# A dense stage of sixteen steps, reordered: one inverse-root per batch, filler matmuls moved, quantiser ahead of evacuation

## The edit

In the loop of the dense stage:

- PE: `logits_and_rows` issues two filler matmuls into bank 7 before it waits for the squares, instead of four into its own pair after that wait; `rank` has one filler instead of three. `dense_down` of a step is issued one turn of the loop sooner.
- ACT: `floor_h` comes before `evac_x1` and `relu` instead of behind them; the exponential of the second routing weight comes at the even turns.
- DVE: `variance` runs once a batch on four columns; `clip_h` follows the new order; the rows of `affine` and of the next step's `gain` stand between the first, dependent operations of `route`; semaphores count rows instead of steps; `yl` has four buffers instead of two.
- POOL: one `power` a batch on four columns, placed behind the first scatter of the batch before; scatters are released row by row.

```diff
@@ -151,7 +151,7 @@
         assert a7[0] <= 8 * EW
         hT1 = carve(small, a, [2, 256])
         sqj = carve(small, a, [2, H], BF16)
-        yl = carve(small, a, [2, 2, EC])
+        yl = [carve(small, a, [2, EC]) for _ in range(2)]
         ssq = carve(small, a, [2, 2])
         vpe = carve(small, a, [2, 2])
         rstd = carve(small, a, [2, 2])
@@ -396,7 +398,7 @@
             def load_l1(b):
                 if b < 3:
                     first_stage_done()
-                w.wait_ge("aff", 2 * b - 4)
+                w.wait_ge("aff", 4 * b - 8)
                 v = e.value_load(ids[0:1, 8 + b:9 + b], min_val=0, max_val=9)
                 r, s = b % 3, S[f"par{b % 3}"]
                 e.dma_start(W1S[:, r:r + 1, 0:P], W1[bass.ds(v, 1)].rearrange("a p k -> p a k")).then_inc(s, 16)
@@ -595,7 +597,7 @@
                 w.wait_ge("pos", b)
                 w.wait_ge("xb", XB_UN)
                 if b < last:
-                    keep_busy(3, 6)
+                    keep_busy(1, 6)
                 w.wait_ge("oh", b + 1)
                 for t in range(5):
                     o = 9 * t if t < 4 else 64
@@ -606,11 +608,13 @@
             def logits_and_rows(s):
                 b = s // 2
+                w.wait_ge("relu", s)
+                if s:
+                    keep_busy(2, 7)
                 w.wait_ge("sq", s - 1)
                 w.wait_ge("rg", RG_ALL)
                 w.wait_ge("const", POOL_TG)
                 w.wait_ge("xb", XB_UN)
-                keep_busy(4 if s else 6, 2 + 2 * (s % 2))
                 w.wait_ge("x1T", s + 1)
                 for t in range(2):
                     for k in range(2):
@@ -810,16 +814,14 @@
             across(KX + 2)
             keep_busy(18, 0)
-            for i in range(1, 17):
-                if i == 2:
-                    dense_down(1)
-                if i >= 2:
-                    logits_and_rows(i - 2)
-                    adapter_in(i - 2)
-                if i <= ST and i != 2:
-                    dense_down(i - 1)
-                if i >= 2:
-                    adapter_out(i - 2)
+            dense_down(0)
+            dense_down(1)
+            for i in range(2, 17):
+                logits_and_rows(i - 2)
+                adapter_in(i - 2)
+                if i < ST:
+                    dense_down(i)
+                adapter_out(i - 2)
                 if i >= 5 and i % 2 == 1:
                     rank((i - 5) // 2)
             logits_and_rows(ST - 1)
@@ -887,11 +889,11 @@
             def squares(s):
                 r = s % 2
-                w.wait_ge("g", s + 1)
-                w.wait_ge("vpe", s - 1)
+                w.wait_ge("g", 2 * s + 2)
+                w.wait_ge("vpe", s // 2)
                 w.wait_ge("sq", s)
                 for t in range(2):
-                    m = e.activation(halves(sqj[:, t, :]), psC(s, t), ACT.Square, bias=yl[:, r, t, E:EC], accum_out=ssq[:, r, t:t + 1])
+                    m = e.activation(halves(sqj[:, t, :]), psC(s, t), ACT.Square, bias=yl[s % 4][:, t, E:EC], accum_out=ssq[:, r, t:t + 1])
                 m.then_inc(S["sq"], 1)
             def shift_h(s):
@@ -1030,18 +1032,19 @@
                     squares(i - 4)
                 if i < ST:
                     shift_h(i)
+                if EARLY <= i < ST:
+                    floor_h(i)
+                if i >= 6 and i % 2 == 0:
+                    second_weight((i - 6) // 2)
                 if i >= 2:
                     evac_x1(i - 2)
                     relu(i - 2)
                 if i % 2 == 1 and i < ST:
                     adapter_gate(i // 2)
-                if EARLY <= i < ST:
-                    floor_h(i)
                 if i % 2 == 0 and 2 <= i < ST + 2:
                     scale_beta(i // 2 - 1)
-                if i >= 5 and i % 2 == 1:
-                    second_weight((i - 5) // 2)
             squares(ST - 2)
+            second_weight(6)
             piece_sum(0)
             piece_sum(1)
             piece_hi(0)
@@ -1209,12 +1212,11 @@
                     w.wait_ge("hu", s - EARLY + 1)
                     e.tensor_scalar(hq[:, s % 2], hq[:, s % 2], 255.0, -128.0, ALU.min, ALU.add).then_inc(S["hq"], 1)
-            def variance(s):
-                r = s % 2
-                w.wait_ge("sq", s + 1)
+            def variance(b):
+                w.wait_ge("sq", 2 * b + 2)
                 w.wait_ge("xb", XB_UN)
-                w.wait_ge("rstd", s - 1)
-                e.tensor_scalar(vpe[:, r, :], ssq[:, r, :], eps2[:, 0:1], eps2[:, 1:2], ALU.mult, ALU.add).then_inc(S["vpe"], 1)
+                w.wait_ge("rstd", b)
+                e.tensor_scalar(vpe, ssq, eps2[:, 0:1], eps2[:, 1:2], ALU.mult, ALU.add).then_inc(S["vpe"], 1)
             def positions(b):
                 w.wait_ge("rk", b + 1)
@@ -1225,51 +1227,65 @@
                 w.wait_ge("place", b + 1)
                 e.tensor_tensor(base, ps[:, 6, 192:201], base, ALU.add).then_inc(S["pos"], 1)
-            def gain(s):
-                b, r = s // 2, s % 2
-                pv = pay[b % 4][:, 2 * r:2 * r + 2, :]
-                o = 2 + 2 * r
+            def sums(s):
+                o = 2 + 2 * (s % 2)
                 w.wait_ge("ad", s + 1)
-                w.wait_ge("lgt", s - 1)
-                w.wait_ge("sq", s - 1)
-                e.tensor_copy(yl[:, r, :, :], ps[:, o:o + 2, P:P + EC]).then_inc(S["yl"], 1)
+                w.wait_ge("lgt", s // 2 - 1)
+                w.wait_ge("sq", s - 3)
+                e.tensor_copy(yl[s % 4], ps[:, o:o + 2, P:P + EC]).then_inc(S["yl"], 1)
+
+            def gain_row(s, t):
+                b = s // 2
+                pv = pay[b % 4][:, 2 * (s % 2) + t, 0:H]
                 w.wait_ge("yl", s + 1)
                 w.wait_ge(f"par{b % 3}", 96 * use(b, 3))
-                for t in range(4):
-                    w.wait_ge(f"sc{b % 4}{t}", 32 * (b // 4))
-                for t in range(2):
-                    m = e.scalar_tensor_tensor(halves(pv[:, t, 0:H]), psC(s, t), yl[:, r, t, E:EC], halves(gS[:, b % 3, :]), ALU.add, ALU.mult)
-                m.then_inc(S["g"], 1)
-
-            def logits(s):
-                b, r = s // 2, s % 2
-                w.wait_ge("rstd", s + 1)
+                for u in range(4):
+                    w.wait_ge(f"sc{b % 4}{u}", 32 * (b // 4))
+                e.scalar_tensor_tensor(halves(pv), psC(s, t), yl[s % 4][:, t, E:EC], halves(gS[:, b % 3, :]), ALU.add, ALU.mult).then_inc(S["g"], 1)
+
+            def gain(s):
+                sums(s)
+                gain_row(s, 0)
+                gain_row(s, 1)
+
+            def logits(b):
+                w.wait_ge("rstd", b + 1)
                 w.wait_ge("xb", XB_WS)
                 if b:
                     w.wait_ge("rt", placed["L2"])
-                for t in range(2):
-                    m = e.scalar_tensor_tensor(Lg[:, 2 * r + t, :], yl[:, r, t, 0:E], rstd[:, r, t:t + 1], bWr[:, E * b:E * b + E], ALU.mult, ALU.add)
+                for r in range(2):
+                    for t in range(2):
+                        m = e.scalar_tensor_tensor(Lg[:, 2 * r + t, :], yl[2 * (b % 2) + r][:, t, 0:E], rstd[:, r, t:t + 1],
+                                                   bWr[:, E * b:E * b + E], ALU.mult, ALU.add)
                 m.then_inc(S["lgt"], 1)
+            def affine_row(s, t):
+                b, r = s // 2, s % 2
+                pv = pay[b % 4][:, 2 * r + t, 0:H]
+                w.wait_ge("rstd", b + 1)
+                w.wait_ge("g", 2 * s + t + 1)
+                w.wait_ge("bsc", b + 1)
+                e.scalar_tensor_tensor(pv, pv, rstd[:, r, t:t + 1], bS[:, b % 3, :], ALU.mult, ALU.add).then_inc(S["aff"], 1)
+
             def affine(s):
-                b, r = s // 2, s % 2
-                pv = pay[b % 4][:, 2 * r:2 * r + 2, :]
-                w.wait_ge("rstd", s + 1)
-                w.wait_ge("g", s + 1)
-                w.wait_ge("bsc", b + 1)
-                for t in range(2):
-                    m = e.scalar_tensor_tensor(pv[:, t, 0:H], pv[:, t, 0:H], rstd[:, r, t:t + 1], bS[:, b % 3, :], ALU.mult, ALU.add)
-                m.then_inc(S["aff"], 1)
+                affine_row(s, 0)
+                affine_row(s, 1)
             def route(b):
-                w.wait_ge("lgt", 2 * b + 2)
+                w.wait_ge("lgt", b + 1)
                 e.tensor_reduce(m1, Lg, AX, ALU.max).then_inc(S["rt"], 1)
+                affine_row(2 * b, 0)
                 w.wait_ge("rt", w.up("rt"))
                 e.tensor_tensor(Eq, Lg, bc(m1), ALU.is_equal).then_inc(S["rt"], 1)
+                affine_row(2 * b, 1)
                 w.wait_ge("rt", w.up("rt"))
                 e.tensor_tensor(Eq, Eq, D4, ALU.mult).then_inc(S["rt"], 1)
+                if b < last:
+                    gain_row(2 * b + 2, 0)
                 w.wait_ge("rt", w.up("rt"))
                 e.tensor_reduce(k1, Eq, AX, ALU.max).then_inc(S["rt"], 1)
+                if b < last:
+                    gain_row(2 * b + 2, 1)
```

(81 more changed lines are left out.)

## The program it belongs to

```python
x = x + L0_ffn(L0_cond(x, lang0))                 # gate/up/silu, h = clip(round(h/scale)), down
h = relu(x @ W1[lang1] + b1[lang1])
z = x + h @ W2[lang1] + b2[lang1]
n = (z - mean(z)) * rsqrt(var(z) + 1e-5) * gamma[lang1] + beta[lang1]
p, i = top_k(softmax(n @ Wr), 2)                  # weights renormalised over the two
x = x + sum_k p_k * ((silu(n @ Wg[i_k]) * (n @ Wu[i_k])) @ Wd[i_k])
```

## The kernel as it stood

| what | value |
|---|---|
| median of 3 runs | 657.2 us (655.97 to 657.23) |
| profiled execution, its own time | 656.94 us |
| its span, first to last instruction | 655.2 us |
| busy over the span | PE 597.3 us, DVE 507.8, ACT 441.7, POOL 371.6 |
| chain that ended last, by engine | PE 57%, DVE 14%, issue 11%, POOL 8%, ACT 5% |
| the same, largest lines | PE L693 33%, PE L744 17% (products of the experts), POOL L1645 5% (scatter) |
| mean granted clock of PE | 0.977 of full |

### Its profile

How to read it: one execution, slowest core, us unless ns; L and a number is a source line. 1 busy time by engine, 2 the same in 40 slices (tenths; PEclk the granted TensorE clock), 3 DMA queues, 4 the chain that set the end, 5 groups by cost and what they waited for, 6 DMA issues and landing times.

```text
span 655.2 us, 16036 instructions
## 1 busy us (share of the span) xinstructions
PE 597.3 (91%) x4394; PEld 411.0 (63%) x4398; DVE 507.8 (78%) x1373; ACT 441.7 (67%) x744; POOL 371.6 (57%) x573
## 2 busy tenths in 40 slices
PE   7898887898994578999999999999999999999994
PEld 2343334676772246777777777776777777777773
DVE  4769995688898889898988888888776666666652
ACT  3659994888875557788777878776675544444442
POOL 4105660047777883666666676766665555555544
PEclk9989999999998689999999999999999999999998
DMA  8812001247658658999988889965766676755552
GB/s 269 286 30 76 1 0 48 85 140 229 199 170 292 209 159 179 235 206 193 193 181 174 182 163 192 209 118 135 144 137 117 115 115 101 120 112 111 100 84 32
DMA packets 157300, 95.67 MB, mean 146 GB/s; under 512 B 107924, under 2 KB 150436, under 8 KB 157220
## 3 DMA queue, kind: packets, MB, share of 16 engines
q1 hardware_dynamic: 142900, 76.12, 47.8%
q0 software_dynamic: 13696, 18.51, 16.3%
q10 hardware_dynamic: 624, 0.03, 0.1%
HBM read 44.72 MB, written 24.68 MB: 106 GB/s over the span
## 4 chain that ended last, share of the span: by engine, by line
PE 57%; DVE 14%; issue 11%; POOL 8%; ACT 5%; DMA 2%; POOLq 1%; SPq 1%; DVEq 0%; ACTq 0%
PE ps L693 33%; PE ps L744 17%; POOL rows L1645 5%; PE ps L672 2%; DVE big L1526 2%; DVE small L1188 1%; DVE big L1363 1%; POOL small L1638 1%; DMA big<-in_LT 1%; PE ps L566 1%; ACT big L950 1%; PE ps L805 1%; DMA big<-in_low 1%; DVE big L1463 1%; POOL out L1683 1%
## 5 line engine op out<-in xcount | busy, mean ns | idle before, releaser
L693 PE MATMUL ps<-big,small 128*128 x1608 | 251.9, 313 | 2.7 <-ACT big L964 1.4
L693 PEld LDWEIGHTS ps<-big,small 128*128 128x128 f16 x1608 | 156.8, 98 | 81.5 <-issue 5.0
L1683 POOL DMA_INDIRECT out<-small x67 | 111.0, 1657 | 136.6 <-DVE small L1488 129.4
L744 PE MATMUL ps<-big,small 128*128 x1105 | 131.2, 273 | 0.0
L744 PEld LDWEIGHTS ps<-big,small 128*128 128x128 f16 x1105 | 105.4, 98 | 11.2
L970 ACT ACTIVATE small<-small 128x704 f16<-128x704 f32 x67 | 52.6, 785 | 77.0 <-DVE small L1463 76.4
L1479 DVE SCALAR_TENSOR_TENSOR small<-small 128x64 f16<-128x64 f32 (+1 forms) x134 | 72.6, 582 | 20.0 <-ACT small L974 20.0
L1463 DVE SCALAR_TENSOR_TENSOR small<-ps,small 128x704 f32<-128x704 f32 x67 | 63.5, 948 | 24.2 <-PE ps L693 23.2
L974 ACT ACTIVATE small<-small 128x704 f16<-128x704 f32 x67 | 59.1, 882 | 28.0 <-DVE small L1473 28.0
L1645 POOL DMA_INDIRECT rows<-small x64 | 66.0, 1032 | 18.0 <-issue 18.0
L1656 POOL TENSOR_SCALAR small<-small 128x1 f32<-128x1 f32 x67 | 72.0, 1075 | 0.0
(11 more groups left out here) (256 smaller groups left out, 1041.6 us busy)
## 6 DMA issues: line engine op xcount, KB each, us to landing
small<-rows SPq DMA_DIRECT2D x67, 130.0 KB, 2.7
big<-in_Wg SPq DMA_DIRECT2D x8, 704.0 KB, 5.2
big<-in_Wu SPq DMA_DIRECT2D x8, 704.0 KB, 5.3
big<-in_Wd SPq DMA_DIRECT2D x8, 640.0 KB, 5.3
big<-in_xT SPq DMA_DIRECT2D x8, 512.0 KB, 6.3
small<-in_xT SPq DMA_DIRECT2D x16, 256.0 KB, 4.0
out<-big SPq DMA_DIRECT2D x16, 256.0 KB, 2.9
rows<-small SPq DMA_DIRECT2D x13, 130.0 KB, 3.2
```

Of the source, the lines that this page charges most:

```text
L693: m = e.matmul(ps[:, 2 * j + h, 0:352], xsT_(t)[:, 2 * xp + k, :], bigh[:, bass.ds(o + (4 * j + 2 * wp + k) * I + 352 * h, 352)], start=(n ...
L744: m = e.matmul(ps[:, 7, 0:H], hTE_(t)[:, hc_, :], bigh[:, bass.ds(o + 8 * I + (6 * wp + c) * H, H)], start=(n == 0), stop=(n == len(terms) ...
L1683: e.indirect_dma_start(out=out[:, :], out_offset=bass.IndirectOffsetOnAxis(ap=tok_(t), axis=0), in_=yw_(t), in_offset=None, compute_op=ALU ...
```

## Measured

Slower: a run takes 3.5% more time than it did.

The changed kernel takes 681.55 us (median of 8 runs, 678.14 to 682.57), beside 657.59 us for the kernel before in the same session: a ratio of 1.035, 95% interval 1.033 to 1.038. The change costs 24.0 us. The span of the profiled execution is 678.0 us (655.2 before).

A forecast was written before the change was run, and what follows sets the result against it. The dense stage's 6.2 us ring was taken as the bound, with DVE and POOL close behind. Saving 1.2 us on each of some seven pairs, 8.4 less about 0.5 for the tail, gave 657.2 - 8 = 649.2 us, range 644 to 656.

The forecast's parts named there:

- Fillers out of the ring, 5.3 us of ACT a step: Dense stage: four PE fillers (1.04 us) leave the 6.2 us squares-rows-evacuation-relu loop; ACT idles 0.87 less, needing about 5.3 a step.
- Three engines near 11 us for a pair, so 11.2: Dense stage: ACT 5.3 us a step, DVE 10.7 to 11.1 and POOL 10.8 a pair; 11.2 expected instead of 12.4.
- One power fewer frees POOL by 0.71 us and its gaps, to 10.8 us for a pair: POOL, dense stage: dropping one power of 0.71 us with its gaps leaves about 10.8 us for two steps.
- Tail: 0.5 us less gain: End of the dense stage: the last route still runs alone, taking about 0.5 us off the 8.4 us gain.
- The strongest way to the other side: PE, dense stage: fewer fillers, more idling, lower clock, products up to twice as long; near 667 us, slower chance 0.10.

## Afterwards

### Why the prediction was wrong

**The cause.** The changed kernel is 24.0 us slower because two hand-overs in the dense stage lost the turn of slack that they had. First, the affine rows of a batch's second half run one turn later, and with three parameter sets in the ring the set they read is the one that batch b+3 has to be loaded into: ACT stood 24.5 us, in five waits, for these loads. With a fourth set alone the kernel took 668.8 us instead of 681.6 (the kernel before: 657.1 and 657.6 in the same two sessions). Second, DVE clips in the same turn what ACT has just floored, ahead of the rows that ACT's next squares wait for; with four sets and the clip moved behind those rows the kernel took 655.8 us, another 13.0 us less and 0.3% under the kernel before (657.7 in that session). The other way round, the kernel before took 674.5 us with only the affine rows moved, and 674.8 us with only the quantiser's order changed. What the second link costs while the first is in place was not tried, so 12.8 and 13.0 us are shares in this order of removal. The kernel of 655.8 us still had the few fillers and the one power a batch, so neither of these makes the loss.

**Fillers out of the ring, 5.3 us of ACT a step: reached in one turn of two.** The prediction moved 1.04 us of fillers ahead of the wait for the squares and took 0.87 us of ACT's idle time out of a turn, which leaves 5.3 us. With both links cut the turns took 5.3 and 6.5 us in alternation (shifts at 146.72, 152.01 and 158.49 us): in the shorter ACT no longer waits for the rows, in the longer it still idles 0.57 us before the evacuation and 0.27 before the relu, as in the kernel before. In the changed kernel itself the turns from step 3 to step 5 took 5.7 us each (shifts at 110.94, 116.65 and 122.37 us), before `route` runs; the same two took 5.0 and 6.2 us before, so nothing is won there. Its chain there is already the ring with the clip in it: squares 1.0, shift 1.5, floor 1.6, clip 0.6 and gain 1.0 us, 5.7 together. The new place of the fillers was never tried alone.

**Three engines near 11 us for a pair, so 11.2: this step failed.** It added up the work of each engine and put a little on top for the single power. It did not ask, for each ring of buffers, in which turn its last reader now stands, nor for each engine's fixed order what waits behind the instruction that was moved. Measured: 16.6 us for a pair; 13.8 with four parameter sets; 11.8 with the clip behind the gain rows as well. Even these 11.8 us are over the 11.2: POOL was full at them, as the next step shows.

**One power fewer frees POOL by 0.71 us and its gaps, to 10.8 us for a pair: mis-sized.** The power of four columns takes 1.04 us, against 0.71 for two, so a pair saves 0.4 us of power and not 0.7. In the kernel before, the chain of waits from 120 to 160 us stands on POOL alone (its scatters, its powers and the gaps between them). With both links cut POOL runs one power and eight scatters in 11.8 us with no gap over 0.30 us (POOL timeline of that run):

```profile
159.00 1.04 POOL L1661 TENSOR_TENSOR small<-small 128x4 f32<-128x4 f32 x1 [0.21 <-DVE small L1223]
160.24 1.03 POOL L1666 DMA_INDIRECT rows<-small  x1 [0.20 <-issue]
...
170.77 1.04 POOL L1661 TENSOR_TENSOR small<-small 128x4 f32<-128x4 f32 x1 [0.21 <-DVE small L1223]
```

The power with its gap takes 1.24 us of that, the scatters with theirs 10.5. So POOL was full at 11.8 us. Eight scatters at the shortest seen there (0.96 us, and 0.30 between) and the power would still be 11.3, so that 11.2 was just out of reach, links or no links. In the changed kernel POOL was not the limit: it stood still up to 12.1 us at a time for its next rows.

**Tail: 0.5 us less gain, mis-sized.** From the shift of step 14 to the first expert products it was 45.4 us before, and 51.7 us after. The fifth wait for parameters (5.2 us, to 211.5 us) lies in this stretch, and so does an input load that stands behind them in SP's order and is in the chain with 5.3 us from 206.87; with four sets the stretch took 50.2 us. The last power stands on POOL behind scatters of batch 6 and is needed by the last logits; the rows and logits of the last steps ran at half clock (L621 in 2.18 us, where 1.10 had been usual). The chain of the changed kernel there (start, us, what):

```profile
213.28 2.18 PE ps L621 x8
...
228.75 0.79 POOL rows L1659
...
229.85 0.96 POOL rows L1659
...
233.64 1.35 POOL rows L1659
235.01 1.05 POOL small L1654
...
247.36 2.99 PE ps L697 x12
```

With both links cut this tail was still 48.5 us, with the power in the same place (POOL timeline of that run):

```profile
210.05 1.65 POOL L1666 DMA_INDIRECT rows<-small  x1 [0.30 <-issue]
211.72 1.04 POOL L1661 TENSOR_TENSOR small<-small 128x4 f32<-128x4 f32 x1
```

That is 3.1 us more than before: about half of what parts 655.8 from the forecast 649.2, the rest being the pair of 11.8 us in place of 11.2. That it is the place of this power was read from the chain, not tried.

**The strongest way to the other side: named, but for the wrong reason.** The prediction gave a slower time a chance of 0.10 through a fallen clock, near 667 us. The clock did fall, to 0.72 in 158 to 170.2 us, where PE was busy for only 7.8 of 12.2 us. But the fillers were not the reason: over 158 to 182.6 us it was 0.77, and with all fillers put back it was still 0.77 and the kernel took 678.2 us (one run), while with the few fillers kept and a fourth parameter set it was 1.00. PE's clock fell where PE waited for the two hand-overs. What the lower clock added to the loss there was not measured apart.

### What to carry to other kernels

When the order on an engine is changed in a loop with several steps in flight, list for every ring of buffers the turn of its last reader and the turn in which the refill is needed, before any busy times are added: here a reader moved by one turn turned a free load into five waits of 3.7 to 6.0 us, which no row of the old profile showed. A faster schedule must also keep one turn between a producer on one engine and a consumer that stands ahead of that producer's own next input on another; else two engines that had overlapped run one after the other. With both kept, ACT's wait behind the fillers was gone in one turn of two, and the whole change was worth 0.3%.

### What the runs showed of the hardware

- A power of 128x4 on POOL took 1.04 us, of 128x2 0.72 us (medians): twice the columns, 0.32 us more.
- From SP's release to the issue of the last of a parameter set's six small loads 4.1 to 5.0 us passed, and that one landed 4.2 to 4.6 us after its issue: from the release of the set to its data 8.3 to 9.7 us (the four sets whose load stands in the chain of the changed kernel).
- The landing of one transposed load of gated rows stood in the chain with 8.62 us in the changed kernel (at 289.63 us), with 9.16 us with four parameter sets, with 8.39 us in the fastest run, and with 8.91 and 7.37 us when the affine rows were put back or only the quantiser's order was changed; in the kernel before, and in the one with only the affine rows moved, no such landing was in the chain. In the changed kernel PE waited 1.5 us for it. It is so with the loss and without it; why it is late was not tried.
